# Three PSUM banks in one ring, softplus from the absolute value, and two moved gate products

### What does this kernel compute?

```python
xn = layer_norm(x, norm_w, norm_b)
att = softmax(q @ k + mask_bias)                  # 16 heads of 16 channels
y = att @ v
h = layer_norm(y, sb_norm_w, sb_norm_b) * (1.0 + scale) + shift      # scale, shift from cond
x = x + silu(h) @ out_w + out_b
...
xn = layernorm(x) * (1.0 + scale) + shift
x_in, z = split(xn @ in_proj_w.T)                 # 512 channels each
u = silu(causal_conv4(x_in) + conv_b)
dt_r, B, C = split(u @ x_proj_w.T, [64, 80])
dt = softplus(dt_r @ dt_proj_w.T + dt_proj_b)
h = h * exp(dt * A) + (dt * u) * B                # scan over the 64 tokens, 16 states per channel
y = (sum over the states of h * C + u * D) * silu(z)
x = x + gate * (y @ out_proj_w.T)
```

### What does the change do?

1. The bank `tr` becomes a third bank of `front`. All 51 products of a tile go through one ring of three banks in the order of `BEHIND`, T and XD among them; `Ring` itself is unchanged.
2. Softplus was ln(1 + exp(min(x, 40))), with a DVE instruction (`cap`) that adds the bias and caps, and a DVE maximum with x at the end. It becomes max(x, 0) + ln(1 + exp(-|x|)): ACT makes |x| straight from the bank, so `cap` is gone from DVE and ACT has one more pass for each of the four chunks. The bias moves into the matmul as a 97th row of `w_dt` against a row of ones in `xd`.
3. DVE multiplies the output product by the gate at units 13 and 16 (were 11 and 15), POOL adds the residual at 18 and 21 (were 16 and 20), and DVE subtracts the maximum of the first scores at unit 1 (was 2).

```diff
-OUT_AT = (11, 15)
-SHIFT_AT = (2, 14, 17, 20, 34, 36, 44, 46)
+OUT_AT = (13, 16)
+SHIFT_AT = (1, 14, 17, 20, 34, 36, 44, 46)
...
-CAP_AT, STEP_AT = (38, 39, 47, 48), (40, 41, 49, 50)
+STEP_AT = (40, 41, 49, 50)
...
-DTU_AT, OUT_ADD_AT = (45, 46, 54, 55), (16, 20)
+DTU_AT, OUT_ADD_AT = (45, 46, 54, 55), (18, 21)
...
-IN_TR = ("XD",) + tuple(f"T{pr}" for pr in range(PAIRS))
...
-    return tuple(p for p in own if (p in IN_TR) == in_tr)
+    return tuple(own)
...
-        w_dt, w_op = sb("w_dt", R + 2 * NS, DI), sb("w_op", P, IC, D)
+        w_dt, w_op = sb("w_dt", R + 2 * NS + 1, DI), sb("w_op", P, IC, D)
...
-        xd = sb("xd", R + 2 * NS, TOK)
+        xd = sb("xd", R + 2 * NS + 1, TOK)
...
-        front = [bank("front0"), bank("front1")]
-        tr, yb, acc, da = bank("tr"), [bank("yb0"), bank("yb1")], bank("acc"), [bank("da0"), bank("da1")]
+        front = [bank("front0"), bank("front1"), bank("front2")]
+        yb, acc, da = [bank("yb0"), bank("yb1")], bank("acc"), [bank("da0"), bank("da1")]
...
-                self.front = Ring(front_before, members(kinds, False), front, group_ready, emptied)
-                self.tr = Ring(tr_before, members(kinds, True), [tr], t_ready, [t_emptied])
+                self.front = Ring(last.front.after if ahead_of is None else ahead_of, members(kinds), front, group_ready, emptied)
...
-                nc.scalar.copy(probT[:, pr % 2], tr[:]).then_inc(t_emptied, 1)
+                nc.scalar.copy(probT[:, pr % 2], products.bank(f"T{pr}")[:]).then_inc(products.taken_sem(f"T{pr}"), 1)
...
-            def softplus(j, m):
-
-                act.wait_ge(cap_ready, j * IC + (m + 1))
-                nc.scalar.activation(pre[:, m % 2], pre[:, m % 2], ACT.Exp).then_inc(sp_exp, 1)
+            def softplus(j, products, m):
+
+                products.ready(act, f"DT{m}")
+                nc.scalar.activation(pre[:, m % 2], products.bank(f"DT{m}"), ACT.Abs).then_inc(sp_abs, 1)
+                act.wait_ge(sp_abs, j * IC + (m + 1))
+                nc.scalar.activation(pre[:, m % 2], pre[:, m % 2], ACT.Exp, scale=-1.0).then_inc(sp_exp, 1)
                 act.wait_ge(sp_exp, j * IC + (m + 1))
                 nc.scalar.activation(pre[:, m % 2], pre[:, m % 2], ACT.Ln, bias=1.0).then_inc(sp_ready, 1)
...
-            def cap(products, m):
-                products.ready(vec, f"DT{m}")
-                v.tensor_scalar(pre[:, m % 2], products.bank(f"DT{m}"), dt_b[:, m:m + 1], SP_CAP, ALU.add, ALU.min).then_inc(cap_ready, 1)
-
             def step_size(j, products, m):
...
-                v.scalar_tensor_tensor(out=stage[:, m % 2, 0], in0=products.bank(f"DT{m}"), scalar=dt_b[:, m:m + 1], in1=pre[:, m % 2], op0=ALU.add, op1=ALU.max).then_inc(products.taken_sem(f"DT{m}"), 1)
+                v.scalar_tensor_tensor(out=stage[:, m % 2, 0], in0=products.bank(f"DT{m}"), scalar=0.0, in1=pre[:, m % 2], op0=ALU.max, op1=ALU.add).then_inc(products.taken_sem(f"DT{m}"), 1)
...
                 for s in range(SUB):
-                    ins = t.transpose(tr[:, s * P:s * P + P], prob[:, pr % 2, s * P:s * P + P], ident[:])
-                ins.then_inc(t_ready, 1)
...
+                    ins = t.transpose(products.bank(f"T{pr}")[:, s * P:s * P + P], prob[:, pr % 2, s * P:s * P + P], ident[:])
+                ins.then_inc(group_ready, 1)
```

More of the change, by code:

```diff
@@ L35 @@
 UNITS = IC * NG * QD
-SP_CAP = 40.0
 BU_RING, HP_RING = 4, 8
 FINISH_AT, STAGED_AT = 2, 3
-OUT_AT = (11, 15)
-SHIFT_AT = (2, 14, 17, 20, 34, 36, 44, 46)
+OUT_AT = (13, 16)
+SHIFT_AT = (1, 14, 17, 20, 34, 36, 44, 46)
 Y_AT = (30, 31, 58, 59)
@@ L85, with members @@
 KINDS = {"scan": ("B2", "B3", "C2", "C3", "Z2", "Z3"), "middle": ("YN", "O", "X0", "X1", "XD", "U", "Z0", "Z1", "DT", "B0", "B1", "C0", "C1"), "attention": ("S", "T", "V"), "ahead": ("XN", "Q", "K")}
-IN_TR = ("XD",) + tuple(f"T{pr}" for pr in range(PAIRS))
-def members(kinds, in_tr):
+def members(kinds):
     names = tuple(p for p in ORDER if p != "OUT" and p[:2] != "PV")
     own = [p for p in names if any(p == k or p.rstrip("01234567") == k for kind in kinds for k in KINDS[kind])]
-    return tuple(p for p in own if (p in IN_TR) == in_tr)
+    return tuple(own)
 class Ring:
@@ L162, in build @@
         emb_b, ada_b = sb("emb_b", P, 2 * DC), sb("ada_b", P, 3 * DC)
-        conv_w, conv_b, dt_b, d_half = sb("conv_w", P, IC, TAPS), sb("conv_b", P, IC), sb("dt_b", P, IC), sb("d_half", P, IC)
+        conv_w, conv_b, d_half = sb("conv_w", P, IC, TAPS), sb("conv_b", P, IC), sb("d_half", P, IC)
         diag_d = sb("diag_d", P, IC, P)
@@ L217, in build @@
         group_ready = sem("group_ready")
-        emptied = [sem("emptied0"), sem("emptied1")]
+        emptied = [sem("emptied0"), sem("emptied1"), sem("emptied2")]
         p_ready = sem("p_ready")
-        t_ready, t_emptied = sem("t_ready"), sem("t_emptied")
         y_ready, o_ready = sem("y_ready"), sem("o_ready")
@@ L226, in build @@
         pre_ready, u_ready = sem("pre_ready"), sem("u_ready")
-        cap_ready, sp_exp, sp_ready, dtu_ready = sem("cap_ready"), sem("sp_exp"), sem("sp_ready"), sem("dtu_ready")
+        sp_abs, sp_exp, sp_ready, dtu_ready = sem("sp_abs"), sem("sp_exp"), sem("sp_ready"), sem("dtu_ready")
         stage_sent = [sem("stage_sent0"), sem("stage_sent1")]
@@ L262, in __init__ @@
                 self.kinds, self.tail, self.last, self.first = kinds, tail, last, first
-                front_before, tr_before = ahead_of or (last.front.after, last.tr.after)
-                self.front = Ring(front_before, members(kinds, False), front, group_ready, emptied)
-                self.tr = Ring(tr_before, members(kinds, True), [tr], t_ready, [t_emptied])
+                self.front = Ring(last.front.after if ahead_of is None else ahead_of, members(kinds), front, group_ready, emptied)
         def run(loop, body):
             scan, middle, attention, ahead = KINDS
-            start = Work((ahead,), False, None, True, (0, 0))
+            start = Work((ahead,), False, None, True, 0)
             body(-3, start)
@@ L277, in run @@
             body(0, work)
-            front_per, tr_per = len(work.front.at) // 2, len(work.tr.at)
+            front_per = len(work.front.at) // len(front)
             with loop(1, TILES - 3) as i:
-                last = Work(work.kinds, True, None, False, (i * front_per + (work.front.before - front_per), i * tr_per + (work.tr.before - tr_per)))
+                last = Work(work.kinds, True, None, False, i * front_per + (work.front.before - front_per))
                 body(i, Work(work.kinds, True, last))
             n = TILES - 4
-            work = Work(work.kinds, True, None, False, (n * front_per + work.front.before, n * tr_per + work.tr.before))
+            work = Work(work.kinds, True, None, False, n * front_per + work.front.before)
             work = Work((scan, middle, attention), True, work)
@@ L296, in build @@
             (lng, "ln_g"), (lnb, "ln_b"), (emb_b, "emb_b"), (ada_b, "ada_b"), (conv_w, "conv_w"),
-            (conv_b, "conv_b"), (dt_b, "dt_b"), (d_half, "d_param"), (a_col, "a_log"),
+            (conv_b, "conv_b"), (d_half, "d_param"), (a_col, "a_log"),
             (v_mask, "mask_cols"),
@@ L579, in take_xd @@
                 products.ready(act, "XD")
-                nc.scalar.copy(xd[:], tr[0:R + 2 * NS, :]).then_inc(t_emptied, 1)
-            def softplus(j, m):
-                act.wait_ge(cap_ready, j * IC + (m + 1))
-                nc.scalar.activation(pre[:, m % 2], pre[:, m % 2], ACT.Exp).then_inc(sp_exp, 1)
+                nc.scalar.copy(xd[0:R + 2 * NS], products.bank("XD")[0:R + 2 * NS, :]).then_inc(products.taken_sem("XD"), 1)
+            def softplus(j, products, m):
[3 more added lines that the diff above has]
+                nc.scalar.activation(pre[:, m % 2], pre[:, m % 2], ACT.Exp, scale=-1.0).then_inc(sp_exp, 1)
                 act.wait_ge(sp_exp, j * IC + (m + 1))
@@ L626, in ahead_step, with attention_step @@
                         take_k(products, m)
-            def attention_step(a, products, in_tr, k):
+            def attention_step(a, products, k):
                 if k in EXP_AT:
@@ L631, in attention_step, with middle_step @@
                 if k in TURNED_AT:
-                    take_probT(a, in_tr, TURNED_AT.index(k))
-            def middle_step(j, products, in_tr, k):
+                    take_probT(a, products, TURNED_AT.index(k))
+            def middle_step(j, products, k):
                 if k == YR_AT:
@@ L663, in middle_step @@
                 if k == XD_AT:
-                    take_xd(in_tr)
+                    take_xd(products)
                 if k in SP_AT:
@@ L667, in middle_step @@
                         with_log()
-                    softplus(j, SP_AT.index(k))
+                    softplus(j, products, SP_AT.index(k))
                 for n in range(2):
@@ L691, in body @@
                     if work.middle:
-                        middle_step(i + 1, work.front, work.tr, k)
```

(51 more changed lines are left out.)

### Where does the old version spend its time?

The page is one execution under the profiler, slowest core; times in us unless marked ns, Lnnn a source line. Parts: engine busy times, 40 slices in busy tenths (PEclk is TensorE's granted clock), DMA queues, the critical chain, the costliest instruction groups (busy, mean ns, idle before and its releaser), DMA issues.

```text
span 2948.9 us, 38325 instructions
## 1 busy us (share of the span) xinstructions
PE 2134.8 (72%) x10696; PEld 984.2 (33%) x10696; DVE 2574.2 (87%) x3516; ACT 1590.7 (54%) x2836; POOL 2025.4 (69%) x1380
## 2 busy tenths in 40 slices
PE   2877777777777777786777877677877777766553
PEld 2543233243433324333233423334343333422111
DVE  2258999989898998989989898998989899899997
ACT  1356565655556455555645656565554646546542
POOL 0016685968668596776858678595866859678897
PEclk8798787887878778788878878878787887877675
DMA  4023134323323332323332322332332333233340
GB/s 132 8 73 80 50 78 94 93 65 93 82 54 79 93 93 65 80 63 78 86 93 78 80 59 65 91 93 70 88 86 50 79 93 86 65 86 86 85 92 23
DMA packets 167008, 227.41 MB, mean 77 GB/s; under 512 B 31248, under 2 KB 83376, under 8 KB 166896
## 3 DMA queue, kind: packets, MB, share of 16 engines
q1 hardware_dynamic: 166896, 226.27, 31.6%
HBM read 175.24 MB, written 50.99 MB: 77 GB/s over the span
## 4 chain that ended last, share of the span: by engine, by line
POOL 38%; issue 33%; DVE 14%; PE 9%; ACT 5%; SPq 1%; POOLq 1%; DMA 0%; DVEq 0%; ACTq 0%
POOL bu L438 30%; DVE hp L857 5%; POOL hp L447 5%; DVE hp L866 3%; PE front L1080 2%; ACT stage L516 2%; PE front L986 2%; ACT da L611 1%; POOL xt L427 1%; POOL stage L453 1%; POOL gate L460 1%; DVE stats L762 1%; PE front L1018 1%; DVE pre L826 1%; PE front L1014 1%
## 5 line engine op out<-in xcount | busy, mean ns | idle before, releaser
L438 POOL TENSOR_TENSOR bu<-rep,b_rep 128x512 f32<-128x512 f32 x1024 | 1578.8, 1551 | 701.3 <-DVE hp L857 677.8
L857 DVE TENSOR_TENSOR_SCAN hp<-da,bu 128x512 f32<-128x512 f32 x1024 | 1232.5, 1211 | 114.1 <-ACT da L611 96.2
L611 ACT ACTIVATE da<-rep,a_col 128x504 f32<-128x504 f32 x1024 | 697.5, 685 | 546.3 <-DVE hp L857 544.0
L866 DVE TENSOR_TENSOR hp<-hp,c_rep 128x512 f32<-128x512 f32 x832 | 640.7, 772 | 0.0
L1095 PE MATMUL acc<-hp,sel_red 128*32 128x512 f32 x2048 | 364.7, 793 | 258.9 <-DVE hp L866 258.8
L986 PE MATMUL front<-xm,w_in 128*128 128x512 f32 x512 | 318.4, 761 | 36.3 <-ACT stage L516 27.7
L1014 PE MATMUL front<-mask_bias,sel_b 128*128 128x512 f32 x256 | 191.4, 839 | 129.6 <-DVE pre L826 87.5
L447 POOL TENSOR_TENSOR hp<-hp,c_rep 128x512 f32<-128x512 f32 x192 | 256.0, 1333 | 0.0
L1080 PE MATMUL front<-xd,sel_bc 96*128 96x512 f32 x256 | 171.9, 791 | 102.0 <-DVE prob L793 60.4
L453 POOL TENSOR_TENSOR stage<-stage,u 128x512 f32<-128x512 f32 x64 | 102.4, 1600 | 173.3 <-DVE stage L850 173.3
L1018 PEld LDWEIGHTS front<-kk,qh 32*64 32x64 f32 x2048 | 151.8, 172 | 138.1 <-issue 138.1
(11 more groups left out here) (111 smaller groups left out, 2959.8 us busy)
## 6 DMA issues: line engine op xcount, KB each, us to landing
rep<-staged SPq DMA_DIRECT2D x512, 256.0 KB, 6.3
staged<-stage SPq DMA_DIRECT2D x64, 512.0 KB, 4.2
xt<-in_x SPq DMA_DIRECT2D x16, 512.0 KB, 3.8
gate<-gate_rows SPq DMA_DIRECT2D x32, 256.0 KB, 4.0
xz<-in_x SPq DMA_DIRECT2D x16, 512.0 KB
x_rows<-xt SPq DMA_DIRECT2D x16, 512.0 KB, 4.7
x_keep<-x_rows SPq DMA_DIRECT2D x16, 512.0 KB, 4.5
out_x<-gate SPq DMA_DIRECT2D x16, 512.0 KB, 3.2
```

What stands on the lines that cost most here:

```text
L438: nc.gpsimd.tensor_tensor(bu[:, k % BU_RING], rep4[:, c % 2, 1, q], b_rep[:, g], ALU.mult).then_inc(bu_ready, 1)
L611: nc.scalar.activation(seqs(da[k % 2][:])[:, :, 1:T], seqs(rep4[:, c % 2, 0, q])[:, :, 1:T], ACT.Exp, scale=a_col[:, u:u + 1]).then_inc(da ...
L857: v.tensor_tensor_scan(hp[:, k % HP_RING], da[k % 2][:], bu[:, k % BU_RING], 0.0, ALU.mult, ALU.add).then_inc(scanned, 1)
L866: v.tensor_tensor(slot, slot, c_rep[:, k // QD % NG], ALU.mult).then_inc(ch_ready, 1)
```

### How fast was the old version?

| | before |
|---|---|
| median of 3 runs | 2948.61 us (2947.85 to 2952.14) |
| profiled execution | 2950.68 us, span 2948.9 us |
| DVE busy | 2574.2 us (87%) |
| PE busy | 2134.8 us (72%) |
| POOL busy | 2025.4 us (69%) |
| ACT busy | 1590.7 us (54%) |
| mean granted PE clock | 0.793 |

### Did it help?

Faster: a run takes 1.6% less time than it did.

| | before | after |
|---|---|---|
| median | 2948.23 us (4 runs) | 2904.71 us (2894.56 to 2906.34, 4 runs) |
| ratio after / before | | 0.9843, 95% interval 0.9818 to 0.9867 |
| profiled execution, span | 2948.9 us | 2901.8 us |
| mean granted PE clock | 0.793 | 0.804 |

What follows compares the result with a forecast made beforehand. The prediction took DVE to bound the steady tiles, busy 160 of 175 us, the rest waits for PE and ACT. Its terms, 40 + 18 + 5 + 24 - 10 = 77 us, gave 2872 us, between 2840 and 2920 us.

Steps and rivals of the forecast that it cites:

- moved gate product: First gate product, two units later: output projection is ready, so 40 us of DVE's 45.8 us wait for PE goes.
- The wait for `acc`: DVE's 36.8 us wait for PE: third bank and the earlier gate wait gone give back about half, 18 us.
- The subtraction of the first scores' maximum at unit 1: First scores at unit 1: frees B3's bank sooner, counted as 5 us gained.
- Softplus at chunks 2 and 3: ACT's added passes hide in its 4.79 us idle; half of DVE's 47.5 us is gained, 24 us.
- Softplus at chunks 0 and 1: ACT has no gap: two more passes cancel DVE's gain and cost about 0.6 us a tile beyond, 10 us lost.

### Why the gain is real but a little over half of what was forecast

**The main cause of the gain is the moved gate product.** A tile is a chain of 64 units, one scan each. At unit 11 DVE, the engine that bounds the tile, stood before the output projection of PE, 7.17 us of matmuls that had only just begun, and idled 45.8 us for it in all; at unit 13 it is ready, and the wait is 9.2 us. Moving the gate products alone, with two banks and the old softplus, gave 2893.26 us (ratio 0.979, interval 0.977 to 0.982); the whole change gave 2904.71 us (ratio 0.984, 0.982 to 0.987). The forecast put 40 us on this step; units 11 to 16 of a tile got 2.5 us shorter, 34 us in tiles 1 to 15. This step was sized right.

**The wait for `acc`, the bank of the sums over states, was sized as 18 us; it gave 35 us or more.** DVE's wait at unit 18 fell from 36.8 to 2.1 us, and units 17 and 18 got 38 us shorter in tiles 1 to 15. The forecast named both causes, a PE that lacks a bank and the gate product's wait ahead of it, and gave the two together half of the wait. The parts show that each does most of it by itself: with the third bank alone the wait is 2.4 us, with the gate move alone 13.4 us. So the bank was worth about 11 us once the gate product was moved (1.0 us a tile at units 17 and 18).

**The subtraction of the first scores' maximum at unit 1 was counted as 5 us; it gave nothing, and beside the third bank it most likely costs.** In the whole change units 1, 2, 3, 4, 6 and 7 changed by +1.3, -1.5, +1.0, -0.8, +0.3 and -0.3 us, which sums to zero. With two banks the two kernels with only the gate moved and with both moved take 4.3 and 4.2 us less per tile. With three banks and the first scores left at unit 2, units 1 to 7 were 0.8 us shorter than before (the -0.8 us of unit 4, without the +0.8 us of units 1 to 3), 10 us in tiles 1 to 15. As the gate move changes nothing in these units, the zero is most likely a gain of the ring that the moved scores took back. The whole change with the scores at unit 2 was not run.

**Softplus at chunks 2 and 3 was counted as 24 us gained; units 47 to 51 gave 0.9 us a tile, 13 us in tiles 1 to 15.** The mechanism was right: ACT had stood idle 4.79 us for DVE's cap and now does the absolute value in that time. DVE loses 2.0 us in units 47 and 48, but 1.1 us come back in units 50 and 51. With this half left on ACT and the caps of chunks 0 and 1 back on DVE, those units keep the same 0.9 us. Beside the third bank more hangs on it: with all four caps back on DVE units 52 to 62 were 1.4 us longer in the mean, in part since a DVE product of 0.67 us took 1.75 us behind a POOL instruction, and leaving the absolute value of chunks 2 and 3 on ACT took the kernel from 2914.65 to 2880.67 us.

**Softplus at chunks 0 and 1 was counted as a loss of 0.6 us a tile, 10 us; units 38 to 42 got 1.2 us longer, 14 us in tiles 1 to 15.** ACT has no gap between the `da` of two units here: behind the first come a table load of 1.28 us, three passes of about 0.6 us and an exponential of the scores, and DVE then waited 2.19 us for the next `da`. The forecast saw this and charged it with the passes only. With the cap put back on DVE for these two chunks the units fell back by 0.8 us, near the 0.6 us forecast; 0.4 us stayed, and the ring alone, with the old cap, has a loss at the same units too (0.7 us). So the passes were sized right, and the term that was missed is the ring's: in the single order a transposition of probabilities (T5) cannot start before DVE has emptied the bank of the first step-size product (DT0), and PE stopped 98.3 us in all for that.

```profile
PE front L1016 <- DVE stage L842: 98.3, 15, 6.8
```

How these stops reach DVE at units 38 to 42 was not isolated. Over the kernel, DVE's wait for `da` rose from 96.2 to 125.9 us, and fell to 94.4 us with the two caps back.

The forecast put the added function's table loads at nothing without a word, and rightly: ACT executed 98 table loads before and 98 after, of 1283 ns each. The Trainium skill, "ScalarE: Activation LUTs", section "Table sets: the hidden batching unit", states that cheap functions such as abs are in every table set; the trace agrees.

**What the forecast left out altogether is the time before the tiles repeat.** The first scan started 15.1 us later and tile 0 took 3.9 us more. Nearly all of it is of two kinds, a late load and PE at its lower clock.

The load: the bias row makes one constant a matrix of 97 rows. In the trace the issue of the next load took 1.92 us in place of 0.43 us:

```profile
17.26 0.43 SPq L312 DMA_DIRECT2D nw<-in_norm_w  x1
```

```profile
17.32 1.92 SPq L305 DMA_DIRECT2D nw<-in_norm_w  x1
```

Some of the issues behind it were late too, and from 21 to 28 us the DMA engines moved only 26 to 32 GB/s, where they had moved over 300 GB/s for the loads ahead. With that load made in two (96 rows and 1, placed later), DVE's first wait fell from 31.8 to 28.2 us, where it was 28.5 us before. The Trainium skill, "DMA: Bandwidth & Descriptors", section "Why a DMA increments its semaphore by 16 and not by 1", states that a transfer uses the largest number of engines up to 16 that divides its slowest dimension: all 16 for 96 partitions, one for 127. By that rule 97, a prime, gets a single engine; the low rate agrees with it.

Up to the first step-size product the changed kernel is 8.3 us later than the kernel before (204.9 against 196.6 us). PE idles 2.7 us more in it, which is the load's part (77.6 to 78.5 us in the four kernels with the 97 rows in one load, 72.7 to 75.0 us in the four others), and is busy 5.5 us more with the same matmuls. This busy time lies between 117.6 and 129.3 us over eight kernels, highest with only the gate products moved, and the granted clock of PE between 100 and 150 us lies between 0.60 and 0.89. It does not follow the parts of the change; what sets it is open.

From the first step-size product to the first scan it takes 40.9 us in place of 34.1 us. Ring and old softplus together take 33.9 us, and so does the change with the cap back on DVE for chunks 0 and 1 (33.8 us); both kernels with the absolute value on ACT for these chunks take 40.9 us. PE does not wait more there in sum (it idles 5.2 us and 6.3 us before), it is busy for 35.7 us and not 27.8 us. Behind a wait of 2.98 us for the bank that the three passes hold, its granted clock is 0.53 over 10 us, where it is 1.00 in all the others, which wait 2.06 us (before) to 2.36 us there: the same 16 matmuls of the scores took 1.97 us and not 1.09 us, as at the lower and the higher of its two levels, 1.2 and 2.4 GHz. That the longer wait brings the clock down is likely by this and was not tried by itself.

Tile 0 is 3.9 us longer, 3.5 us with the absolute value on chunks 2 and 3 alone and 1.2 us with all four caps on DVE, and the added time of the first two lies mostly at units 36 and 38. There, too, the 16 matmuls of one set of scores take 1.97 us in the three kernels with the absolute value on chunks 2 and 3, and 1.09 us in the five without it.

**Together:** in the repeated tiles the ring of three banks and the new softplus are worth about 0.5 us a tile on top of the moved units, 7 us in tiles 1 to 15 (4.6 and 2.3), and the same two executions give back 10.7 us before (7.0 us ahead of the first scan, 3.7 us in tile 0), mostly while PE ran at its lower clock. Their sum over the kernel is zero within what the runs resolve: 2897.83 us with all of the change and the load mended, 2902.57 us with the moved units alone, with ratios of 0.982 (0.979 to 0.985) and 0.983 (0.981 to 0.986).

In the forecast's own terms, in tiles 1 to 15: 34 us for 40 at the gate, 38 for 18 at `acc`, nothing for 5 at the first scores, 13 for 24 and a loss of 14 for 10 at softplus, and about 4 us lost elsewhere, which makes 67 for 77. That these two sums lie so near each other is in part luck: the term for `acc` was 20 us too small, the four others together 26 us too large. Most of the way from 67 to the 44 us of the whole is the late start and tile 0, 19 us, for which the forecast has no term.

### What carries over to other kernels?

When a fixed schedule has one idle stretch in front of one instruction, try first to move that instruction past other work of the same engine: here two constants gave the gain of a change with many parts. Waits on one engine that follow each other are not to be added up as separate gains, since the cure of the first can shorten the next. Work that is shifted to a less busy engine is free only in the stretches where that engine idles; the same pass gained time at units 47 to 51 and cost time at units 38 to 42. And a part that is judged by the repeated tiles alone can cost elsewhere: here the time before the first scan, which no term of the forecast covered, took back 15 us.

### What did the runs show of the hardware?

A load of 97 partitions held up the constants by 3.6 us for 2 KB more data than a load of 96. The same four matmuls of 128x512 took 3.77 us and 1.88 us within one tile: these are the two levels of PE's clock, 1.2 and 2.4 GHz, and a prologue bound by PE moved its end with them. And a DVE product of 128x512 took 1.75 us in place of 0.67 us when it began 0.08 us behind a POOL instruction. This is no single case: in the kernel before, 162 of these products began within 1.05 us behind the start of a POOL instruction of 128x512, and 145 of them ended 1.80 to 1.84 us behind that start, whatever their own start; of the other 670 products only one took over 0.9 us. The two rows of PE for the pair of durations, from the change with all caps on DVE:

```profile
1399.19 3.77 PE L987 MATMUL front<-xm,w_in 128*128 128x512 f32 x4
...
1403.24 1.88 PE L987 MATMUL front<-xm,w_in 128*128 128x512 f32 x4
```
